# Vision block in float32: the last block's expert layer in two halves of the columns

**Profiler page.** One profiled execution on the slowest core, in us unless ns is written; L12 is line 12 of the kernel. 1 busy time (PEld: TensorE's weight loads), 2 busy tenths in 40 slices (PEclk: granted clock), 3 DMA queues, 4 the chain that ended last, 5 costly groups with the idle time before them and its releaser, 6 DMA issues.

```text
span 1120.2 us, 28719 instructions
## 1 busy us (share of the span) xinstructions
PE 1091.2 (97%) x12476; PEld 538.7 (48%) x12476; DVE 528.5 (47%) x1039; ACT 584.5 (52%) x657; POOL 15.1 (1%) x48
## 2 busy tenths in 40 slices
PE   7799999999999999999999999999999999999997
PEld 3233333445444454555555455555555555554543
DVE  6688856428056372645537365463624141322305
ACT  2456666565646464554546455464545545454543
POOL 4010000000000000000000000000000000000000
PEclk6789999999999999999999999999999999999999
DMA  6636612122125222231412223140010101010000
GB/s 154 146 90 148 149 30 61 28 64 54 24 57 120 49 67 44 67 79 42 107 34 58 56 68 80 39 103 15 17 36 11 41 11 41 11 36 6 11 1 20
DMA packets 22385, 63.87 MB, mean 57 GB/s; under 512 B 3550, under 2 KB 7454, under 8 KB 21868
## 3 DMA queue, kind: packets, MB, share of 16 engines
q1 hardware_dynamic: 22172, 61.77, 23.3%
q10 hardware_dynamic: 80, 0.16, 0.0%
HBM read 53.31 MB, written 5.47 MB: 52 GB/s over the span
## 4 chain that ended last, share of the span: by engine, by line
PE 94%; DMA 2%; DVE 1%; ACT 1%; issue 1%; SPq 0%; DVEq 0%
PE z_ps L755 39%; PE scores L744 38%; PE both L596 5%; PE both L726 4%; PE both L587 2%; DMA filter_ring<-filters 1%; PE both L734 1%; DMA xin<-x_dram 1%; PE both L652 1%; PE both L642 1%; PE both L673 1%; PE both L692 1%; PE both L683 1%; PE scores L596 0%; PE both L718 0%
## 5 line engine op out<-in xcount | busy, mean ns | idle before, releaser
L979 ACT ACTIVATE probs<-scores 128x1024 f32<-128x1024 f32 x504 | 488.7, 1021 | 458.3 <-PE scores L744 458.3
L744 PE MATMUL scores<-g_t,keys_t 64*64 64x512 f32 x4096 | 513.9, 594 | 2.7 <-ACT g_t L958 1.2
L755 PE MATMUL z_ps<-probs,keys 64*64 64x512 f32 x4096 | 507.7, 591 | 0.0
L744 PEld LDWEIGHTS scores<-g_t,keys_t 64*64 64x64 f32 x4096 | 214.0, 134 | 235.3 <-issue 228.5
L755 PEld LDWEIGHTS z_ps<-probs,keys 64*64 64x64 f32 x4096 | 200.0, 133 | 187.1 <-issue 180.1
L1214 DVE SCALAR_TENSOR_TENSOR hidden<-both,chosen 128x1024 f32<-128x1024 f32 x44 | 53.9, 1225 | 200.6 <-PE both L596 186.4
L1154 DVE TENSOR_TENSOR hres<-hres,tap_product 128x504 f32<-128x504 f32 (+1 forms) x128 | 88.1, 688 | 11.2 <-issue 0.9
L1149 DVE SCALAR_TENSOR_TENSOR tap_product<-filter_ring,w,xin 128x504 f32<-128x504 f32 (+1 forms) x120 | 89.2, 743 | 7.8 <-DMA filter_ring<-filters 4.0
L596 PE MATMUL both<-y_t,w 64*64 64x512 f32 x448 | 60.9, 589 | 0.0
L726 PE MATMUL both<-hidden,w 64*64 64x512 f32 x448 | 56.8, 592 | 0.0
L1255 DVE COPY o_sb<-both 128x512 f32<-128x512 f32 x14 | 9.7, 691 | 85.2 <-PE both L726 85.2
(11 more groups left out here) (165 smaller groups left out, 558.2 us busy)
## 6 DMA issues: line engine op xcount, KB each, us to landing
filter_ring<-filters SPq DMA_DIRECT2D x90, 384.0 KB, 5.4
chosen<-choices SPq DMA_DIRECT2D x44, 256.0 KB
out_dram<-out_sb SPq DMA_DIRECT2D x32, 128.0 KB, 2.6
xin<-x_dram SPq DMA_DIRECT2D x6, 528.0 KB, 10.8
g_t<-g_t SPq DMA_DIRECT2D x24, 128.0 KB, 6.3
hidden<-once_dram SPq DMA_DIRECT2D x1, 930.0 KB, 15.5
choices<-onehot_t SPq DMA_DIRECT2D x22, 32.0 KB, 1.6
hidden<-once_dram SPq DMA_DIRECT2D x1, 576.0 KB, 7.2
```

Of the source, the lines that this page charges most:

```text
L744: last = T.matmul(scores[rows_of(h), c, r * 512:(r + 1) * 512], keys_t[rows_of(r), i // NQ % 2, k * 128 + 64 * h:k * 128 + 64 * h + 64], g ...
L755: last = T.matmul(z_ps[rows_of(c), h, :], keys[rows_of(h), i // NQ % 2, 2 * k + r, :], probs[rows_of(h), (2 * g + c) % RING, r * 512:(r + ...
L979: A.activation(probs[:, unit % RING, :], scores[:, c, :], ACT.Exp, scale=first_scale[:, 0:1] if n == 0 and g <= ASKED else SCALE).then_inc ...
```

**Old kernel.**

- time, median of 3 runs: 1120.71 us (1116.73 to 1121.17)
- the profiled execution: 1122.1 us, its span 1120.2 us
- TensorE busy: 1091.2 us (97%)
- VectorE busy: 528.5 us (47%)
- ScalarE busy: 584.5 us (52%)
- chain that ended last: PE 94%, DMA 2%, DVE 1%, ACT 1%, issue 1%

**Task.**

```python
# x: (4, 64, 64, 64) float32
h = tok(x)                               # conv 1x1, batch norm, relu, conv 1x1 -> 9 weights per pixel, weighted 3x3 sum
h = h + attention(layernorm(h))          # 4 images, 4096 tokens, 64 features
h = h + experts(layernorm(h))

def experts(xf):                         # E = 32 experts, H = 16, D = 64
    idx = argmax(xf @ router_w.T + router_b)
    hid = relu(xf @ W1[idx] + b1[idx])
    return relu(hid @ W2[idx] + b2[idx])
```

**Patch.** For the last block alone: the biases of `o2` are put ahead of `hid3`, in the PSUM place `both`. The second product is computed in two halves of 256 columns, one PSUM bank each; each product now contracts over all 128 rows, so there is no second bank to add. ScalarE copies the first half while TensorE computes the second, VectorE copies the second. The transposes, the results and the stores are done for one half of the tiles and then for the other: four stores of half the size in the place of two. The first half's transposes are written to the place of `hid3`.

```diff
-AT_THE_END |= {f"{name}@{BLOCKS - 1}": k for name, k in (("hid0", 7), ("hid1", 8), ("hid2", 9), ("hid3", 7), ("o2", 8))}
+AT_THE_END |= {f"{name}@{BLOCKS - 1}": k for name, k in (("hid0", 7), ("hid1", 8), ("hid2", 9), ("hid3", 7), ("o2", 0), ("fin", 8))}
...
-                   9: at(m, "hid0 hid1 hid2 hid3"), 10: at(m - 1, "out"), 15: at(m, "o2"), 16: at(m, "fin")})
+                   9: at(m, "hid0 hid1 hid2 bias hid3"), 10: at(m - 1, "out"), 15: at(m, "o2"), 16: at(m, "fin")})
...
+                parts = 2 if m == BLOCKS - 1 else 1
+                for part in range(parts):
+                    tiles = slice(part * BT // parts, (part + 1) * BT // parts)
+                    if parts > 1:
+                        sp.wait_ge(last_out_ready, part + 1)
+                    for half in range(HH):
+                        rows = out.rearrange("b (c h q t) w -> b q h c t w", c=C, h=HH, q=NQ)[m // NQ, m % NQ, half, :, tiles]
+                        sp.dma_start(rows.rearrange("c t w -> c (t w)"),
+                                     out_sb[half * C:(half + 1) * C, m % 2, tiles, :].rearrange("c t w -> c (t w)")
+                                     ).then_inc(out_stored[m % 2], 16)
...
+            def turn_back(to, first, end):
+
+                for j in range(first, end):
+                    for r in range(2):
+                        for h in range(2):
+                            last = T.matmul(to[rows_of(h), r, j * 64:(j + 1) * 64],
+                                            o2_sb[rows_of(r), j * 128 + h * 64:j * 128 + h * 64 + 64],
+                                            ident[rows_of(r), rows_of(r)], start=True, stop=True)
+                return last
+
+            def begin_last(full):
+
+                wait_free(full)
+                wait_drained(f"ot@{BLOCKS - 1}")
+                for s in range(2):
+                    for part in range(2):
+                        for r in range(2):
+                            T.matmul(both[rows_of(r), s, 0:256], b2_parts[rows_of(r), part, :], onehot_t[rows_of(r), half_of(s)],
+                                     start=(part == 0), stop=False)
+
+            def finish_last(mine):
+
+                for s in range(2):
+                    for f in range(FT):
+                        if s == 0:
+                            wait_drained(f"hid{f}@{BLOCKS - 1}")
+                            pe.wait_ge(upper_hidden, f + 1)
+                        for r in range(2):
+                            last = T.matmul(mine[rows_of(r), s, 0:256], w2[:, f, :], hidden[:, f, r, half_of(s)], start=False,
+                                            stop=(f == FT - 1))
+                    if s == 0:
+                        last.then_inc(lower_ready, 1)
+                return last
...
+                elif i == BLOCKS - 1:
+
+                    pe.wait_ge(upper_hidden, FT)
+                    pe.wait_ge(lower_copied, 2)
+                    turn_back(place[places.of[f"hid3@{i}"]], 0, 2).then_inc(lower_ready, 1)
+                    wait_drained(f"o2@{i}")
+                    turn_back(mine, 2, 4).then_inc(done, 1)
...
+                if name == "o2" and i == BLOCKS - 1:
+                    act.wait_ge(lower_ready, 1)
+                    A.copy(o2_sb[:, half_of(0)], both[:, 0, 0:256]).then_inc(lower_copied, 1)
...
+                if full == f"fin@{BLOCKS - 1}":
+                    k = places.of[full]
+                    dve.wait_ge(lower_ready, 2)
+                    put_out(i, place[places.of[f"hid3@{i}"]][:, :, 0:128], 0, 2).then_inc(last_out_ready, 1)
+                    dve.wait_ge(filled[k], places.nth[full])
+                    put_out(i, place[k][:, :, 128:256], 2, 4).then_inc(last_out_ready, 1)
+                    return
...
+                elif name == "o2" and i == BLOCKS - 1:
+                    V.tensor_copy(o2_sb[:, half_of(1)], mine[:, 1, 0:256]).then_inc(done, 1)
```

More of the change, by code:

```diff
@@ L59 @@
 KEPT_AT, KEPT_N = columns(KEPT)
-NONE = ("sum", "ln", "pow", "aw", "z", "pre", "out")
+NONE = ("sum", "ln", "pow", "aw", "z", "pre", "out", "bias")
 CHOSEN_BY_DMA = range(3, BLOCKS - 2)
@@ L314, in vit_block_kernel @@
         lower_copied, out_ready = sem("lower_copied"), sem("out_ready")
+        lower_ready, last_out_ready = sem("lower_ready"), sem("last_out_ready")
         choices_stored, choices_loaded = sem("choices_stored"), sem("choices_loaded")
@@ L368, in store_block @@
                     sp.wait_ge(out_ready, 1)
-                else:
+                elif m < BLOCKS - 2:
                     sp.wait_ge(drained[places.of[fin]], places.nth[fin])
[L371 to L375, removed]
+                parts = 2 if m == BLOCKS - 1 else 1
[8 more added lines that the diff above has]
+                                     ).then_inc(out_stored[m % 2], 16)
             def store_filters(i):
@@ L466, in _ @@
             for k in range(2):
-                sp.wait_ge(out_stored[k], 32 * BLOCKS // 2)
+                sp.wait_ge(out_stored[k], 32 * (BLOCKS // 2 + k))
         @block.gpsimd
@@ L615, in fill @@
                     begin_hidden(f"hid{name[3:]}@{i}")
+                elif name == "bias":
+                    begin_last(f"o2@{i}")
                 if name.startswith(NONE):
@@ L712, in fill @@
                     if i == BLOCKS - 1:
-                        pe.wait_ge(upper_hidden, 2)
+                        finish_last(mine).then_inc(done, 1)
+                        return
                     for part in range(2):
@@ L721, in fill @@
                         wait_drained(f"hid{f}@{i}")
-                        if i == BLOCKS - 1:
-                            pe.wait_ge(upper_hidden, f + 1)
                         for h in range(2):
@@ L728, in fill @@
                     last.then_inc(done, 1)
+                elif i == BLOCKS - 1:
[4 more added lines that the diff above has]
+                    turn_back(mine, 2, 4).then_inc(done, 1)
                 else:
                     wait_drained(f"o2@{i}")
[L731 to L737, removed]
+                    turn_back(both, 0, 4).then_inc(done, 1)
             def score(n, g, c):
@@ L926, in drain @@
                     A.copy(conv1[:, :, 0:256], both[:, :, 0:256]).then_inc(drained[k], 1)
-                if name == "o2" and i >= BLOCKS - 2:
+                if name == "o2" and i == BLOCKS - 2:
                     k = places.of[full]
@@ L1174, in whole_z, with put_out @@
                     V.tensor_tensor(z_sb[:, :], z_sb[:, :], z_ps[:, 1, :], ALU.add).then_inc(z_copied, 1)
-            def put_out(i, experts):
+            def put_out(i, experts, first=0, end=BT // 2):
                 if i > 1:
@@ L1180, in put_out @@
                 for r in range(2):
-                    by_half = [t[:, i % 2].rearrange("p (j r) w -> p j r w", r=2)[:, :, r] for t in (out_sb, h2)]
+                    by_half = [t[:, i % 2].rearrange("p (j r) w -> p j r w", r=2)[:, first:end, r] for t in (out_sb, h2)]
                     last = V.scalar_tensor_tensor(by_half[0], experts[:, r].rearrange("p (j w) -> p j w", w=D), 0.0,
@@ L1257, in drain @@
                     else:
-                        dve.wait_ge(lower_copied, i - (BLOCKS - 3))
+                        dve.wait_ge(lower_copied, 1)
                     V.tensor_tensor(o2_sb[:, :], o2_sb[:, :], mine[:, 1, :], ALU.add).then_inc(done, 1)
```

**Effect.** The edit hardly moved the run time (-0.2%).

| | before | after |
|---|---|---|
| median of 20 runs each | 1121.13 us | 1118.59 us |
| lowest to highest | 1116.73 to 1122.72 | 1116.07 to 1120.91 |
| the profiled execution, and its span | 1122.1, 1120.2 us | 1118.53, 1116.7 us |
| ratio, 95% interval | | 0.998 (0.9972 to 0.9989) |

The time fell by about 2.5 us; the interval allows for 1.2 to 3.1 us (0.0011 and 0.0028 of 1121.13). The whole interval lies within half a per cent.

A forecast was written before the change was run, and what follows sets the result against it. TensorE was taken as busy through the unchanged attention blocks, with an unhidden dependent chain in the last ten microseconds. A last store starting 1.2 us earlier plus 0.4 for its half size gave 1.6 less: 1119.1 us, range 1115.5 to 1122.6.

The forecast's parts named there:

- Biases in a wait of TensorE: 0.4 saved.: Last block: the biases run while TensorE waits ahead of the last hidden tile, saving 0.4 us.
- Products over 128 rows and 64 columns run side by side.: Second product of the last block: its two output halves run in parallel, so it still costs 3.46 us.
- the prediction's way to a slower kernel: Second product: 128-row products do not run side by side, doubling it to 6.9; about 1122.5 us, chance of slower 0.03.
- The addition goes, ScalarE's copy is hidden, a half of the transposes and results is left.: Behind the second product: DVE copy 0.42, half the transposes 0.37, results 0.5 per half; results end 1.9 us earlier.
- Four stores in a row hold back the end.: Final stores: at about 0.6 us each on SyncE, the last starts near 1116.2, gaining only 1.2 us.
- The last store carries half the data: 0.4 more.: Last store to the kernel's end: half the data gains perhaps another 0.4 us.

**Why the prediction was right, and which of its terms were off.**

The main cause: the chain of dependent steps behind the last hidden tile, with nothing to hide it, is shorter. From the end of that tile's products to the end of the span it took 10.33 us before (10.32 in a second profile of the same code) and 8.90 after the change, 1.43 us less. Of these, 0.97 come from the early biases and from sums over all 128 rows, which need no addition of two banks; the work in halves with its four stores gives the other 0.46. The rest of the kernel is untouched. The prediction said 1.6 us less, 1119.1 us; measured were 1118.59 us against 1121.13 before, 2.5 less, with an interval of 1.2 to 3.1 less. The launches alone hardly test it: unchanged code against itself stayed within half a per cent too, and that 1119.1 came so near to 1118.59 is in part luck. It is the profiles that bear out the steps, one by one:

- **Biases in a wait of TensorE: 0.4 saved.** Right. They took 0.43 us behind the last hidden tile before; now they take 0.44 and fill the 0.45 us in which TensorE waited for the drains of the first hidden tile. The last hidden tile's products end no later for them: counted from the end of the last addition of the attention's sums (1090.97 + 0.70 = 1091.67 before, 1088.83 + 0.70 = 1089.53 after) they end 18.23 us later in both kernels.
- **Products over 128 rows and 64 columns run side by side.** Right, but the product was taken to cost the same as before, and 0.17 was missing. The second product took 3.63 us where four quadrants of 64 rows took 3.46; with 512 columns at a time it took 3.61. Had the two output halves run in turn, it would have been near 6.9, an estimate of twice 3.46; that was the prediction's way to a slower kernel, and it did not come. The page "TensorEngine Tiling (Array Packing)" of the Trainium skill, "Tiling Modes", lists 128×64 as two tiles that work in parallel, and this trace agrees. It adds there that a change of the tiling mode drains TensorE. Here the mode changes at the product, which is longer by 0.17 with 256 columns at a time and by 0.15 with 512; that the drain is the cause was not isolated.
- **The addition goes, ScalarE's copy is hidden, a half of the transposes and results is left.** Right. Copy and addition cost 1.40 us with their waits before (1113.80 to 1115.20), the copy of one half 0.46 after. The results ended 1.80 us earlier, where about 1.9 was forecast; the product's 0.17 is about what is missing. With the 128-row sums and early biases but no halves they ended 0.97 earlier.
- **Four stores in a row hold back the end.** Right in kind, and the strongest limit on the gain: the last store started only 1.11 us earlier (forecast 1.2), though the results were there 1.80 earlier. From the first to the last of the four starts it was 1.79 us, three times 0.6, as forecast. With the last block's stores whole again, two in the place of four, the chain was 0.38 us shorter than with the change (8.52). With two of the four issued by ScalarE it was 1.00 shorter (7.90). The page "DMA: Bandwidth & Descriptors" of the Trainium skill, "Rules for kernel authors", says that spreading transfers over engines brings no bandwidth and saves only issue time; that fits, as issue time is what was short here.
- **The last store carries half the data: 0.4 more.** This term was somewhat too large. From the start of the last store to the end of the span it was 2.85 us with 128 KB before and 2.53 with 64 KB after: 0.32. Most of that stretch did not shrink with the size. So the two terms of the sum, 1.2 and 0.4, measured 1.11 and 0.32, which is 1.43 in the place of 1.6.

The 2.5 us between the medians are not all explained by 1.43. The two profiles differed by 3.57 us, of which 2.14 arose ahead of the end of the last hidden tile's products. A second profile of the kernel before reached that point 4.03 us earlier than the first, so a difference of that size arises in unchanged code. All of it is there by 110 us: from a copy by ScalarE that starts at 105.35 to 109.35 us to the end of the last hidden tile's products, six profiles took 1000.50 to 1000.56 us, two of the kernel before and four of kernels with the change or parts of it. So in the profiles nothing but the last stretch is faster. The medians scatter as well. The kernel before had 1121.13 us over 20 launches and 1120.06 over 35 others, which is 1.07 apart. Against itself it gave a ratio of 0.9998 (0.9988 to 1.0008), which is plus or minus 1.1 us; the interval of the change, 1.2 to 3.1 us, includes 1.43. That the start of the kernel had a share in the rest of the 2.5 us is likely, but was not shown for the launches without a profile.

**What to carry to other kernels.**

A change to a chain that hangs off the end of a long kernel is best measured in the profile, from a point just ahead of it that both kernels share: here that distance repeated to 0.02 us, while whole spans of the same code differed by 4. Such a small difference has to be read from starts in hundredths of a us, as a span rounded to a tenth hides part of it. Before the last results are cut into parts, count what a store costs the engine that issues it: at 0.6 us each, four half stores on one engine gave away 0.38 us of what the halves had gained, which two whole stores kept; with a second idle engine issuing two of the four halves the chain was 1.00 us shorter than with one engine. A sum that was split over two row halves for the sake of four quadrants can use all rows with two output halves at nearly the same TensorE time, and saves the addition of the two banks.

**What the runs showed of the hardware.**

How early TensorE's granted clock rises for good after the start differs from profile to profile, also of unchanged code, and the scatter of a kernel that is otherwise repeatable goes with it. The windows of the first 100 us (stretch; us, PE busy and records, PEld, DVE, ACT, POOL; granted clock, DMA share, GB/s), for the kernel before:

```profile
0.00:30.00 30.00, 21.93 (x84) 9.38 (x84) 18.24 (x46) 7.38 (x15) 11.91 (x45) 0.63 0.61 144
...
50.00:60.00 10.00, 2.67 (x48) 1.44 (x44) 8.60 (x19) 1.34 (x2) 2.28 (x2) 0.77 0.36 88
60.00:65.00 5.00, 5.00 (x28) 1.44 (x24) 4.69 (x7) 2.05 (x2) 0.89 (x2) 0.50 0.32 81
65.00:70.00 5.00, 5.00 (x50) 1.53 (x48) 3.94 (x7) 2.94 (x3) 0.00 (x0) 0.93 0.68 172
```

and for the second profile of the same code:

```profile
0.00:30.00 30.00, 18.59 (x84) 8.10 (x84) 18.72 (x47) 8.28 (x15) 11.88 (x45) 0.77 0.61 146
...
50.00:60.00 10.00, 4.30 (x52) 2.02 (x52) 8.68 (x18) 1.61 (x2) 3.16 (x3) 0.68 0.28 67
60.00:65.00 5.00, 5.00 (x48) 1.65 (x44) 4.37 (x7) 2.85 (x4) 0.00 (x0) 0.96 0.71 161
65.00:70.00 5.00, 5.00 (x52) 1.75 (x48) 4.13 (x7) 2.96 (x4) 0.00 (x0) 1.00 0.61 157
```

TensorE was mostly idle from 50 to 60 us, and then busy without a break. In the first profile the granted clock stayed at the lower of its two levels (0.50, which is 1.2 GHz) through 60 to 65 us, and 28 records of products ran in them; in the second it was at 2.4 GHz for nearly all of that stretch (0.96), and 48 ran. In the first 30 us the mean clock was 0.63 and 0.77, and 84 records in either took 21.93 and 18.59 us of TensorE. The page "TensorE: Matmul & The Clock Gate" of the Trainium skill, "Part 1: The HAM clock gate", says that the same kernel sees a different number of matmuls at the low clock from run to run; these two profiles agree. All six profiles fit, two of the kernel before and four of kernels with the change or parts of it: the granted clock from 60 to 65 us was 0.96, 0.92, 0.79, 0.63, 0.50 and 0.50, and in that order the last hidden tile's products ended at 1105.87, 1106.40, 1107.76, 1109.29, 1109.45 and 1109.90. From 70 us on it was 1.00 in all of them up to 1090 us. How much of the 4.03 us is the clock and how much the waits for loads in the first 60 us was not separated.
